# Sparse attention: first scores and chunk maxima two steps ahead, and the selection on GpSimd

### What is the reference?

```python
scores = jnp.einsum('bhqd,bhkd->bhqk', q, k) / math.sqrt(HEAD_DIM)
masked = jnp.where(causal[None, None], scores, NEG)
chunk_max = padded.reshape(b, N_HEADS, s, n_chunks, CHUNK).max(axis=-1)   # CHUNK = 16
_, topk_idx = jax.lax.top_k(chunk_max, k_top)                             # k_top = 8
chunk_mask = jnp.any(topk_idx[..., None] == jnp.arange(n_chunks), axis=-2)
tok_mask = jnp.repeat(chunk_mask, CHUNK, axis=-1)[..., :s]
allowed = causal & (tok_mask | init_mask | recent_mask)     # first 128 keys, last 128 keys
attn = jax.nn.softmax(jnp.where(allowed, scores, NEG), axis=-1)
out = jnp.einsum('bhqk,bhkd->bhqd', attn, v)
```

### What was edited?

Pieces and chunk maxima of step s+2, not s+1, are issued among the slots of step s. Cm and t8 have three buffers and Qr six. DVE does the maxima of step s+2 and then the normalisation of step s. The selection (`dve_select`, now `pool_select`) is the same list of operations on GpSimd, which also issues the prefetches of later weights. The list `ring` that hands out the four shared PSUM banks follows the new order.

```diff
         sem("a_" + n) for n in ("clear", "s1", "cm", "cb", "t8", "mneg", "forced", "own", "sel", "m", "mt", "mtev",
                                 "st", "exp", "av", "zr", "on", "ot", "otev")]
     kv_l = [sem(f"a_kv{j}") for j in range(2)]
-    q_l = [sem(f"a_q{j}") for j in range(4)]
+    q_l = [sem(f"a_q{j}") for j in range(6)]
     scale = 1.0 / math.sqrt(HD)
     steps = [(g, i if g % 2 == 0 else NUNIT - 1 - i) for g in range(NKV) for i in range(NUNIT)]
     NS = len(steps)
...
 
     def pieces_before(s, k):
 
-        return min(len(pieces[s + 1]), 2 * (k + 1)) if s + 1 < NS else 0
-
-
-    ring = [("piece", 0, k) for k in range(len(pieces[0]))] + [("mask", 0, 0)]
+        return min(len(pieces[s + 2]), 2 * (k + 1)) if s + 2 < NS else 0
+
+
+    ring = [("piece", s, k) for s in range(2) for k in range(len(pieces[s]))] + [("mask", 0, 0)]
     for s in range(NS):
         for k in range(len(slots[s])):
-            ring += [("piece", s + 1, j) for j in range(pieces_before(s, k - 1) if k else 0, pieces_before(s, k))]
+            ring += [("piece", s + 2, j) for j in range(pieces_before(s, k - 1) if k else 0, pieces_before(s, k))]
             if s and k == min(2, len(slots[s]) - 1):
                 ring.append(("context", s - 1, 0))
+        if s + 2 < NS:
+            ring += [("piece", s + 2, j) for j in range(pieces_before(s, len(slots[s]) - 1), len(pieces[s + 2]))]
         if s + 1 < NS:
-            ring += [("piece", s + 1, j) for j in range(pieces_before(s, len(slots[s]) - 1), len(pieces[s + 1]))]
             ring.append(("mask", s + 1, 0))
     ring.append(("context", NS - 1, 0))
     at = {use: u for u, use in enumerate(ring)}
 
     with contextlib.ExitStack() as s2:
         sb2 = lambda n, sh, dt: s2.enter_context(nc.sbuf_tensor(n, sh, dt))
-        Cm = [sb2(f"Cm{j}", [128, 4, 128], F32) for j in range(2)]
-        t8 = [sb2(f"t8{j}", [128, 4, 8], F32) for j in range(2)]
+        Cm = [sb2(f"Cm{j}", [128, 4, 128], F32) for j in range(3)]
+        t8 = [sb2(f"t8{j}", [128, 4, 8], F32) for j in range(3)]
         ngm = sb2("ngm", [128, 4, 1], F32)
         sel = sb2("sel", [128, 4, 128], F32)
         M = [sb2(f"M{j}", [128, 4, 128], BF16) for j in range(2)]
...
         rz = sb2("rz", [128, 2, 2, 1], F32)
         On = [sb2(f"On{j}", [128, 4, HD], BF16) for j in range(2)]
         Vb = [sb2(f"Vb{j}", [128, 16, HD + 1], BF16) for j in range(2)]
-        Qr = [sb2(f"Qr{j}", [128, 4, 128], BF16) for j in range(4)]
+        Qr = [sb2(f"Qr{j}", [128, 4, 128], BF16) for j in range(6)]
         ps1 = [s2.enter_context(nc.psum_tensor(f"ps1{j}", [128, 512], F32)) for j in range(4)]
         pst = [s2.enter_context(nc.psum_tensor(f"pst{j}", [128, 512], F32)) for j in range(2)]
         pso = [s2.enter_context(nc.psum_tensor(f"pso{j}", [128, 512], F32)) for j in range(2)]
...
         def sp():
             sp_group(0)
             for s, (g, i) in enumerate(steps):
-                if s >= 4:
-                    sync.wait_ge(av, slot_end[s - 4])
-                sync.dma_start(out=Qr[s % 4][:].rearrange("p h q -> p (h q)"),
-                               in_=qscr[g][:, i * 512:(i + 1) * 512]).then_inc(q_l[s % 4], 16)
-                if s % 8 == 3 and g + 1 < NKV:
+                if s >= 6:
+                    sync.wait_ge(av, slot_end[s - 6])
+                sync.dma_start(out=Qr[s % 6][:].rearrange("p h q -> p (h q)"),
+                               in_=qscr[g][:, i * 512:(i + 1) * 512]).then_inc(q_l[s % 6], 16)
+                if s % 8 == 5 and g + 1 < NKV:
                     sp_group(g + 1)
 
         def pe_bank(u):
...
             bank = pe_bank(at["piece", s, k])
             last = o + n == tiles[s] * 128
             if k == 0:
-                te.wait_ge(q_l[s % 4], 16 * (s // 4 + 1))
+                te.wait_ge(q_l[s % 6], 16 * (s // 6 + 1))
                 te.wait_ge(kv_l[g % 2], 32 * (g // 2 + 1))
-            ins = te.matmul(bank[:, 0:n], Qr[s % 4][:, h, :], Kb[g % 2][:, o:o + n], start=True, stop=True)
+            ins = te.matmul(bank[:, 0:n], Qr[s % 6][:, h, :], Kb[g % 2][:, o:o + n], start=True, stop=True)
             if last:
                 ins = te.matmul(bank[:, n - 128:n], identb[:], con["tri_qk"][:], start=False, stop=True,
                                 skip_group_check=True)
...
             if r >= 2:
                 te.wait_ge(ex, r - 1)
             te.matmul(pst[r % 2][:], Kb[g % 2][:, kt * 128:(kt + 1) * 128],
-                      Qr[s % 4][:].rearrange("p h q -> p (h q)"), start=True, stop=False)
+                      Qr[s % 6][:].rearrange("p h q -> p (h q)"), start=True, stop=False)
             if tri:
                 te.matmul(pst[r % 2][:], identb[:], con["tri_" + tri][:], start=False, stop=False)
             if k == 0:
...
             ins.then_inc(ot, 1)
 
         def pe():
-            for k in range(len(pieces[0])):
-                pe_piece(0, k)
+            for s in range(2):
+                for k in range(len(pieces[s])):
+                    pe_piece(s, k)
             pe_maskT(0)
             lag = None
             for s in range(NS):
...
                 for k in range(len(slots[s])):
                     pe_slot(s, k)
                     for j in range(ahead, pieces_before(s, k)):
-                        pe_piece(s + 1, j)
+                        pe_piece(s + 2, j)
                     ahead = pieces_before(s, k)
                     if lag:
                         pe_context(*lag)
                     lag = (s, k)
                     if s and k == min(2, len(slots[s]) - 1):
                         pe_turn(s - 1)
+                if s + 2 < NS:
+                    for j in range(ahead, len(pieces[s + 2])):
+                        pe_piece(s + 2, j)
                 if s + 1 < NS:
-                    for j in range(ahead, len(pieces[s + 1])):
-                        pe_piece(s + 1, j)
                     pe_maskT(s + 1)
             pe_context(*lag)
             pe_turn(NS - 1)
 
         def dve_maxima(s):
-            t, p = tiles[s], s % 2
+            t, p = tiles[s], s % 3
             n = t * 8
-            if s >= 2:
-                vec.wait_ge(md, s - 1)
+            if s >= 3:
+                vec.wait_ge(md, s - 2)
             for k, (h, o, w) in enumerate(pieces[s]):
                 u = at["piece", s, k]
                 vec.wait_ge(s1, piece_end[s] - len(pieces[s]) + k + 1)
...
                                   rz[:, b].to_broadcast([128, 2, HD]), ALU.mult).then_inc(ond, 1)
 
         def dve():
-            for j in range(2):
-                vec.memset(M[j][:], 0.0).then_inc(clear, 1)
-            vec.wait_ge(clear, 2)
-            for s in range(2):
-                dve_maxima(s)
-                dve_select(s)
+            dve_maxima(0)
+            dve_maxima(1)
             for s in range(NS):
-                dve_norm(s)
                 if s + 2 < NS:
                     dve_maxima(s + 2)
-                    dve_select(s + 2)
-
-        def dve_select(s):
-
-            p, n = s % 2, tiles[s] * 8
-            vec.wait_ge(t8d, s + 1)
-            vec.tensor_scalar(ngm[:], t8[p][:, :, 0:1], -1.0, None, ALU.mult).then_inc(mneg, 1)
-            vec.tensor_tensor(Cm[p][:, :, 0:16], Cm[p][:, :, 0:16], con["force"][:], ALU.add).then_inc(forced, 1)
-            vec.wait_ge(forced, s + 1)
-            vec.memset(Cm[p][:, :, n - 8:n], 1e30).then_inc(own, 1)
-            vec.wait_ge(own, s + 1)
+                dve_norm(s)
+
+        def pool_select(s):
+
+            p, n = s % 3, tiles[s] * 8
+            gp.wait_ge(t8d, s + 1)
+            gp.tensor_scalar(ngm[:], t8[p][:, :, 0:1], -1.0, None, ALU.mult).then_inc(mneg, 1)
+            gp.tensor_tensor(Cm[p][:, :, 0:16], Cm[p][:, :, 0:16], con["force"][:], ALU.add).then_inc(forced, 1)
+            gp.wait_ge(forced, s + 1)
+            gp.memset(Cm[p][:, :, n - 8:n], 1e30).then_inc(own, 1)
+            gp.wait_ge(own, s + 1)
             for h in range(4):
-                ins = vec.tensor_scalar(sel[:, h, 0:n], Cm[p][:, h, 0:n], t8[p][:, h, 7:8], 2e30, ALU.is_ge, ALU.mult)
+                ins = gp.tensor_scalar(sel[:, h, 0:n], Cm[p][:, h, 0:n], t8[p][:, h, 7:8], 2e30, ALU.is_ge, ALU.mult)
             ins.then_inc(seld, 1)
-            vec.wait_ge(seld, s + 1)
-            vec.wait_ge(mneg, s + 1)
+            gp.wait_ge(seld, s + 1)
+            gp.wait_ge(mneg, s + 1)
             if s >= 2:
-                vec.wait_ge(mt, s - 1)
+                gp.wait_ge(mt, s - 1)
             for h in range(4):
-                ins = vec.tensor_scalar(M[p][:, h, 0:n], sel[:, h, 0:n], -1e30, ngm[:, h, 0:1], ALU.add, ALU.min)
+                ins = gp.tensor_scalar(M[s % 2][:, h, 0:n], sel[:, h, 0:n], -1e30, ngm[:, h, 0:1], ALU.add, ALU.min)
             ins.then_inc(md, 1)
-            vec.wait_ge(md, s + 1)
+            gp.wait_ge(md, s + 1)
 
         def pool():
+            for j in range(2):
+                gp.memset(M[j][:], 0.0).then_inc(clear, 1)
```

(3 more changed lines are left out.)

### Where does the old version spend its time?

The page is one execution under the profiler, slowest core; times in us unless marked ns, Lnnn a source line. Parts: engine busy times, 40 slices in busy tenths (PEclk is TensorE's granted clock), DMA queues, the critical chain, the costliest instruction groups (busy, mean ns, idle before and its releaser), DMA issues.

```text
span 2627.8 us, 39031 instructions; the slowest of 8 cores (2615.7 to 2627.8 us)
## 1 busy us (share of the span) xinstructions
PE 2329.4 (89%) x13248; PEld 1123.6 (43%) x13248; DVE 1005.0 (38%) x2637; ACT 721.4 (27%) x1118; POOL 150.8 (6%) x277
## 2 busy tenths in 40 slices
PE   4699999999999976886887788688899999989997
PEld 2244444444444433443444344344444444435543
DVE  0212112112221125765766676676311122123276
ACT  0111111111111112553455455355300000014354
POOL 4011011101101000000000000000000000000000
PEclk9799999999999987998999999899999999989998
DMA  9946445534444312212112110000066677658464
GB/s 161 166 71 109 83 69 89 89 71 75 81 85 75 60 46 65 44 34 55 25 41 43 46 39 12 29 9 9 25 139 144 136 165 167 159 154 209 124 278 187
DMA packets 93420, 241.02 MB, mean 92 GB/s; under 512 B 10544, under 2 KB 27184, under 8 KB 82736
## 3 DMA queue, kind: packets, MB, share of 16 engines
q0 software_dynamic: 43408, 117.98, 28.2%
q1 hardware_dynamic: 40608, 103.78, 11.4%
q10 hardware_dynamic: 9216, 16.78, 2.1%
HBM read 306.10 MB, written 50.36 MB: 136 GB/s over the span
## 4 chain that ended last, share of the span: by engine, by line
PE 77%; DVE 8%; DMA 6%; issue 4%; ACT 3%; another core or an unknown queue 0%; DVEq 0%; POOL 0%; SPq 0%; ACTq 0%; POOLq 0%
PE pf L217 29%; PE pw L715 15%; PE ps L452 5%; PE pso L492 4%; PE pB L963 4%; PE pst L479 4%; PE pf L201 4%; PE pst L473 3%; DVE Cm L537 3%; DMA zscr<-zst 2%; PE pA L803 2%; PE pA L804 2%; DMA XA<-xbT 2%; ACT mT L605 1%; ACT PT L621 1%
## 5 line engine op out<-in xcount | busy, mean ns | idle before, releaser
L217 PE MATMUL pf<-XA,WS 128*128 128x512 bf16 x3584 | 776.6, 380 | 6.2 <-DMA WS<-wP 6.2
L217 PEld LDWEIGHTS pf<-XA,WS 128*128 128x128 bf16 x3584 | 350.7, 98 | 428.5 <-issue 8.7
L621 ACT ACTIVATE PT<-pst 128x512 bf16<-128x512 f32 x632 | 377.4, 597 | 364.5 <-PE pst L479 358.5
L715 PE MATMUL pw<-WS,XA 128*128 128x512 bf16 x2048 | 447.1, 382 | 5.0 <-DVE zst L727 4.1
L537 DVE TENSOR_REDUCE Cm<-ps 128x32 f32<-128x512 f32 (+1 forms) x640 | 357.8, 626 | 12.3 <-PE ps L454 8.5
L271 DVE TENSOR_TENSOR t<-pf,ck 128x512 f32<-128x512 f32 x96 | 66.4, 691 | 755.5 <-PE pf L217 585.2
L715 PEld LDWEIGHTS pw<-WS,XA 128*128 128x128 bf16 x2048 | 201.2, 98 | 250.5 <-issue 12.2
L492 PE MATMUL pso<-Vb,PT 128*128 128x129 bf16 x2528 | 250.4, 222 | 53.0 <-DVE On L559 38.2
L479 PE MATMUL pst<-mT,expand_sb 128*128 128x512 bf16 x632 | 244.7, 387 | 37.1 <-ACT mT L605 37.1
L492 PEld LDWEIGHTS pso<-Vb,PT 128*128 128x128 bf16 x2528 | 172.9, 98 | 202.8 <-issue 166.2
L473 PE MATMUL pst<-Qr,WS 128*128 128x512 bf16 x632 | 246.6, 390 | 0.0
(11 more groups left out here) (89 smaller groups left out, 1621.9 us busy)
## 6 DMA issues: line engine op xcount, KB each, us to landing
WS<-wP POOLq DMA_DIRECT2D x192, 256.0 KB, 7.5
WS<-woP POOLq DMA_DIRECT2D x32, 1024.0 KB, 8.7
XA<-xbT POOLq DMA_DIRECT2D x32, 512.0 KB, 86.7
wres<-xo ACTq DMA_DIRECT2D x64, 256.0 KB, 8.2
zscr<-zst SPq DMA_DIRECT2D x64, 256.0 KB, 7.9
zp<-zscr SPq DMA_DIRECT2D x32, 512.0 KB, 6.3
XA<-zscr SPq DMA_DIRECT2D x6, 2048.0 KB, 9.2
y<-XA SPq DMA_DIRECT2D x12, 1024.0 KB, 4.8
```

Source lines behind the costliest of these rows:

```text
L217: ins = te.matmul(ps[bank][:], WS[:, m % 4, c, :], x, start=(c == 0), stop=(c == 31))
L621: sc.activation(PT[r % 6][:], pst[r % 2][:], AF.Exp, scale=scale).then_inc(ex, 1)
L715: ins = te.matmul(pw[i][:], OB[:, h * OWN + i * 128: h * OWN + (i + 1) * 128], ring[:, p % 3, c, :], start=(h == 0), stop=(h == 31))
```

### How fast was the old version?

| | before |
|---|---|
| time, median of 3 (lowest, highest) | 2641.96 us (2626.75, 2808.9) |
| profiled execution | 2629.39 us |
| span of its slowest core (all cores 2615.7 to 2627.8) | 2627.8 us |
| PE busy | 2329.4 us (89%) |
| DVE busy | 1005.0 us (38%) |
| ACT busy | 721.4 us (27%) |
| POOL (GpSimd) busy | 150.8 us (6%) |
| chain that ended last | PE 77%, DVE 8%, DMA 6%, issue 4%, ACT 3% |

### Faster or slower?

The kernel now needs 2.9% less time.

The changed kernel took 2556.36, 2556.23 and 2556.99 us. Against the kernel before on the same chip the ratio is 0.9705, 95% interval [0.9638, 0.9771]: faster by 3.0%, about 78 us off 2634, the mean of 2626.75 and 2641.96 us. (In some executions the cores of one die, sometimes of both, run at a lower clock and are up to some 12% late; all comparisons leave these out.) The profiled execution took 2556.36 us, its slowest core (core 1) spans 2554.6 us.

A forecast was written before the change was run, and what follows sets the result against it. TensorE was taken to carry the attention stage, losing idle time at the turns of its 64 steps. 70.7 (M) - 8 (On) - 4 (start) + 8 (clock), about 67 us off some 2635, gave 2569 us, range 2545 to 2610.

The forecast's parts named there:

- Direction: Whole kernel: faster by over 2% at chance 0.62, within 2% at 0.32, slower at 0.06.
- main cause: Attention stage: TensorE's mask transposes wait 70.7 us for M, 36 times; with maxima a step earlier nearly all goes.
- the term for the granted clock: Attention stage, short steps: clock 0.91 beside 1.00 for long ones; fewer gaps should give back some 8 us.
- GpSimd's part: Selection on GpSimd: even at four times DVE's 1.5 us a step, 6 us, it fits into a step.
- The wait for On: TensorE's 38.2 us wait grows by 8 us, as DVE reduces a larger step before normalising in rising groups.
- The small terms: The start costs some 4 us more, the first selection being exposed on GpSimd; the mT wait stays at 37.1 us.
- The other side: Selection on GpSimd: operations over 1 us outlast the short steps, the wait returns behind GpSimd, 2650 us; no chance given.

### Why was the prediction right in its mechanism, and wrong in its sizes?

The prediction said that the kernel would be faster by about 67 us, at 2569 us (2545 to 2610), because the wait of TensorE for the selection M, 70.7 us, nearly all goes. The kernel took 2556 us, about 78 us less than before, 72.5 of them in the attention stage. Direction, main cause and range were right. The step that failed is the term for the granted clock: it was put at 8 us and measured 22. That the sum still came near is partly luck: the waits were forecast to fall by 62.7 us (70.7 for M, less 8 for On) and fell by 50.5, so that the two errors offset each other.

- **Main cause: the lead takes the selection out of TensorE's turn.** The lead means that score pieces and chunk maxima are made two steps ahead and not one. The wait for M fell from 70.7 us in 36 places to 6.4 us in 4. With the lead alone, the selection left on DVE ahead of the normalisation, no wait for M was left, and the stage took 845.8 us where it took 890.4 before and 817.9 with the whole change: 44.6 of the 72.5 us. With GpSimd alone, at a lead of one step, the wait rose to 256.3 us and the kernel to 2867 us. The change is thus no sum of two gains: GpSimd costs 226 us without the lead and brings 27.9 us on top of it.
- **GpSimd's part was not seen.** The prediction only asked whether GpSimd would be fast enough, at four times DVE's price and 6 us a step. It was, and the 6 us were met, but by luck: that figure took two of the selection's five groups of instructions, at four times DVE's 1.5 us; measured were 528 ns an operation against 254 to 257, twice the price, and with all five groups and their gaps 6.0 us a selection against 2.6. The prediction did not say what leaving the selection on DVE would cost. With the lead alone, in the short rising steps, the normalisation stood right behind the selection and part of the time came back as a wait of TensorE for On, the normalised output: 64.6 us against 46.2. With the selection put behind the normalisation instead, it held back the next chunk maxima, and TensorE waited 145 us for score banks (2793 us in all). DVE has 313.4 us to spare, but only ahead of the normalisation, which must come at once; an engine of its own has no such order.
- **The step that failed, the clock term: 8 us forecast, 22 us found.** TensorE's busy time in the stage fell from 721.0 to 698.9 us for the same matmuls, while the mean granted clock rose from 0.96 to 0.99. At a turn from falling to rising steps the granted clock was 0.89 before, with 16.5 us of waits at 7 mask transposes in 75.9 us, and 1.00 after. The Trainium skill says in "TensorE: Matmul & The Clock Gate", What's actually happening, that the clock is set "based on how busy the PE has been recently"; the traces agree with this, 0.89 with the waits and 1.00 without. When the waits of the kernel before were filled with matmuls whose results are overwritten, and the wait itself was kept, the clock of that stretch was 1.00 and the stage's own matmuls took 695 to 699 us, as little as with the whole change. The clock alone thus accounts for the 22 us of busy time. In that run only 11.8 us of them shortened the stage, because the waits for On and for mT, the copied transpose of M, grew by 5.2 and 2.6 us.
- **The wait for On: size right, reason wrong.** The forecast was 8 us more, because DVE reduces a larger step's maxima in the rising groups before it normalises; the wait rose by 8.0 us, from 38.2 to 46.2. But DVE in the changed kernel was waiting for the value product at all 64 normalisations, so it was never late. In the kernel before with the waits filled by matmuls, where DVE's order is unchanged, On already costs 43.4 us in 60 places. On core 5 of the kernel before 13 of the 64 steps show no wait for On, and in 12 of these 13 TensorE ran at its lower clock for part of the step. So the growth goes with the clock: a faster TensorE comes to its next value product sooner and waits there for DVE. The size was met by luck.
- **The small terms.** The start costs more, but 2.4 us and not the 4 of the forecast: from the first piece to the first mask transpose it takes 7.6 us against 5.2. The wait for mT, forecast as unchanged, is 40.7 us against 37.1.
- **The other side** (a GpSimd operation over 1 us, the wait back behind GpSimd, 2650 us) did not come: even the largest operation, over 128 columns, took 714 ns, and the wait behind GpSimd is 6.4 us.

### What carries over to other kernels?

When one engine's wait is for a chain of another's work, moving the chain a step ahead can remove the wait even at twice the price of each operation, whereas the slower engine without the lead made all 64 steps wait here, 256.3 us in place of 70.7. Idle time of an engine is worth only what its place in the order allows: DVE's 313 us lay in front of one operation that must come at once, and the same 2.6 us of work ahead of it or behind it made a difference of 205 us. Price a wait of TensorE above its idle time, and count also what the granted clock loses around it: here 50.5 us less of waits brought 22 us less of busy time, 149 us more (GpSimd without the lead) cost 76, and 82 us more (the selection behind the normalisation) cost 83.

### What did the runs show of the hardware?

An operation of one tensor on GpSimd is not near DVE's rate here. The selection's last operation by size, on GpSimd in the changed kernel (groups kept apart by shape):

```profile
L590 POOL TENSOR_SCALAR M<-sel,ngm 128x128 bf16<-128x128 f32 x32 | 22.9, 714 | 4.3 <-POOL sel L583 2.4
...
L590 POOL TENSOR_SCALAR M<-sel,ngm 128x16 bf16<-128x16 f32 x32 | 11.0, 345 | 4.3 <-POOL sel L583 2.4
```

and on DVE in the kernel before:

```profile
L592 DVE TENSOR_SCALAR M<-sel,ngm 128x128 bf16<-128x128 f32 x32 | 7.0, 281 | 2.0 <-DVE sel L585 2.0
...
L592 DVE TENSOR_SCALAR M<-sel,ngm 128x16 bf16<-128x16 f32 x32 | 5.2, 230 | 2.2 <-DVE sel L585 2.2
```

From 16 to 128 columns GpSimd adds (714 - 345) / 112 = 3.3 ns a column and DVE (281 - 230) / 112 = 0.46 ns. The Trainium skill, "GPSIMD Engine Reference", Engine selection, calls GpSimd some 2 times slower for two inputs and roughly at line rate for one; the measurement decides, and it is 1.5 times at 16 columns and 2.5 times at 128 for this operation of one tensor and one scalar a row, while the operation of two tensors took 316 ns against 219, 1.4 times.

I had not expected that DVE keeps its speed beside 314 us of GpSimd work in the same stage: its reductions, which read PSUM, took 626 ns before and 628 after, and its normalising operation 419 and 420.

The clock of TensorE answers to matmuls whose results nobody uses as it does to useful ones: 212 of them in the waits raised the clock of a turn from 0.89 to 1.00, and the other matmuls of the stage took about 22 us less.
